# Attention masks as 64-row products on different quarters of the array, and a new order of the work at both layer ends

**Profiler page.** The page is one execution under the profiler, slowest core; times in us unless marked ns, Lnnn a source line. Parts: engine busy times, 40 slices in busy tenths (PEclk is TensorE's granted clock), DMA queues, the critical chain, the costliest instruction groups (busy, mean ns, idle before and its releaser), DMA issues.

```text
span 817.9 us, 22744 instructions
## 1 busy us (share of the span) xinstructions
PE 750.1 (92%) x8800; PEld 575.1 (70%) x8800; DVE 520.6 (64%) x1496; ACT 396.3 (48%) x738; POOL 404.9 (50%) x379
## 2 busy tenths in 40 slices
PE   4998988999999997989997999589999999998994
PEld 3887865676777666878873788357777777647884
DVE  6878875777777674788883455376666675633441
ACT  3455422877777763435420454146666644404441
POOL 3522341667666665643654133215555556842554
PEclk9999998999999997999999999899999998999998
DMA  8311880000000001300002111100000000022331
GB/s 275 106 42 32 309 261 1 2 2 2 2 2 2 2 3 46 110 27 27 14 14 83 35 49 48 68 1 4 4 3 2 4 2 3 22 84 37 43 42 10
DMA packets 20235, 37.36 MB, mean 46 GB/s; under 512 B 5033, under 2 KB 15026, under 8 KB 19618
## 3 DMA queue, kind: packets, MB, share of 16 engines
q1 hardware_dynamic: 14464, 29.44, 11.2%
q0 software_dynamic: 5072, 4.68, 2.9%
q10 hardware_dynamic: 594, 1.78, 0.6%
HBM read 30.16 MB, written 14.63 MB: 55 GB/s over the span
## 4 chain that ended last, share of the span: by engine, by line
PE 70%; DVE 11%; issue 8%; ACT 4%; DMA 3%; POOL 3%; SPq 1%; POOLq 0%; DVEq 0%; ACTq 0%
PE PS L1689 6%; PE PS L1487 6%; PE PS L1588 5%; PE PS L1488 4%; PE PS L2005 4%; PE PS L1489 4%; PE PS L1696 4%; PE PS L1779 4%; PE PS L1783 3%; PE PS L1986 3%; PE PS L1718 3%; PE PS L1988 3%; PE PS L1987 3%; PE PS L1483 2%; PE PS L1996 2%
## 5 line engine op out<-in xcount | busy, mean ns | idle before, releaser
L660 POOL TENSOR_TENSOR big<-stage,big 128x512 f16<-128x512 f32 x160 | 183.6, 1163 | 103.4 <-ACT stage L855 102.9
L851 ACT ACTIVATE big<-PS 128x512 f16<-128x512 f32 x160 | 95.7, 598 | 46.0 <-PE PS L1747 33.8
L1283 DVE TENSOR_REDUCE mpad<-PS 128x4 f16<-128x512 f32 x96 | 66.8, 697 | 59.5 <-PE PS L1724 47.5
L855 ACT ACTIVATE stage<-PS 128x512 f32<-128x512 f32 x160 | 96.1, 600 | 6.2 <-POOL big L660 6.0
L1689 PE MATMUL PS<-masksb,identb 128*128 128x512 bf16 x256 | 87.6, 388 | 3.1 <-DVE mpad L1283 1.1
L1588 PE MATMUL PS<-w,big 128*128 128x128 f32 x576 | 80.3, 283 | 9.6 <-DVE big L1173 9.4
L1588 PEld LDWEIGHTS PS<-w,big 128*128 128x128 f32 x576 | 72.2, 193 | 19.5 <-DVE big L1173 15.0
L1139 DVE SCALAR_TENSOR_TENSOR residual<-PS,cw,residual 128x128 f32<-128x128 f32 x288 | 80.5, 342 | 4.5 <-PE PS L1588 4.5
L798 ACT ACTIVATE big<-PS,b 128x512 f32<-128x512 f32 x72 | 49.3, 685 | 68.0 <-PE PS L1489 65.4
L1173 DVE SCALAR_TENSOR_TENSOR big<-PS,b,big 128x512 f32<-128x512 f32 x72 | 53.8, 748 | 31.6 <-ACT big L798 31.2
L498 POOL TENSOR_TENSOR rstd<-ve,halfpow 128x4 f32<-128x4 f32 (+1 forms) x32 | 28.3, 885 | 91.6 <-DVE ve L1253 56.6
(11 more groups left out here) (253 smaller groups left out, 1822.5 us busy)
## 6 DMA issues: line engine op xcount, KB each, us to landing
xs_dram<-in_c_zero SPq DMA_DIRECT2D x8, 1032.0 KB, 19.8
stage<-in_w SPq DMA_DIRECT2D x8, 512.0 KB, 3.7
last_row<-in_w_last SPq DMA_DIRECT2D x8, 512.0 KB, 3.7
q<-xs_dram SPq DMA_DIRECT2D x46, 64.5 KB, 1.8
v<-in_w SPq DMA_DIRECT2D x1, 2048.0 KB, 8.5
big<-in_wqk SPq DMA_DIRECT2D x2, 512.0 KB, 5.1
out_x<-residual SPq DMA_DIRECT2D x1, 1024.0 KB, 4.0
stage<-in_w ACTq DMA_DIRECT2D x1, 896.0 KB, 7.0
```

The costliest lines, as they stand in the source:

```text
L660: pool.tensor_tensor(prob16[1][:, at_r, :, :], prob[:, r % 2, :, :], prob16[0][:, at_r, :, :], ALU.subtract).then_inc(s["pl"], 1)
L851: act.activation(prob16[0][:, (NR * par + r) % 8, :, :], sc, ACT.Exp)
L855: act.activation(prob[:, r % 2, :, :], sc, ACT.Exp).then_inc(s["pf"], 1)
L1283: dve.tensor_reduce(dst, PS[:, r % 2, :].rearrange("p (g k) -> p g k", g=G), AX.X, ALU.max, negate=True).then_inc(s["mx"], 1)
```

**Starting point.**

- time, median of 3 runs: 827.57 us (825.3 to 827.98)
- profiled execution: 819.66 us, span 817.9 us
- granted TensorE clock, mean: 0.964
- TensorE busy: 750.1 us, 92%
- VectorE, ScalarE, GpSimd busy: 520.6, 396.3, 404.9 us
- chain that ended last: PE 70%, DVE 11%, issue 8%, ACT 4%
- L1689, the masks: 256 products of 128x512, 87.6 us
- L1696, the fills: 336 products of 128x224, 53.2 us
- L1483, `heat`: 176 products of 128x512, 49.6 us
- L660, GpSimd's split of the exponentials: 160, 183.6 us

**Task.**

```python
x = x + 0.5 * _L0_ffn_ref(_layernorm(x), ...)   # gated: 8 experts, top 2, and a shared one
x = x + _L0_attn_ref(_layernorm(x), ...)        # causal attention, 16 heads of 8, alibi
x = x + 0.5 * _L0_ffn_ref(_layernorm(x), ...)
x = x + 0.5 * _L1_ffn_ref(_layernorm(x), ...)   # routed: 8 experts, top 1
x = x + _L1_attn_ref(_layernorm(x), ...)        # banded attention, window 64
x = x + 0.5 * _L1_ffn_ref(_layernorm(x), ...)
# causal: att = softmax(q @ k.T / sqrt(8) + alibi + (-inf above the diagonal)) @ v
# banded: keys j of a block with c <= j < c + 64 for query c, the rest -inf
```

**Patch.** A mask becomes two products of 64 contraction rows, one for each half of the output partitions. Plain masks use rows 0 to 63 of the array, turned ones rows 64 to 127. For the half whose output rows lie elsewhere than its input rows, `masksb` gets four more planes with its halves exchanged. The statistics and normalised rows of the gated layer's first chunk move one step ahead, and what follows them moves within the last step. In the last banded step GpSimd issues six scatters where it issued ten, and the other four follow in the routed layer; the fills of the banded layer are placed elsewhere.

```diff
@@ GpSimd, last step of an attention layer
-                                if is_last(now) and n in heads and r in (1, 5, 7):
-                                    c = (1, 5, 7).index(r)
+                                if is_last(nxt) and n in heads and r == 9:
+                                    rstd_of(ph[heads[n]], 4 * nth[heads[n]], slice(0, CH))
+                                if is_last(now) and n in heads and r in (8, 10):
+                                    c = r // 2 - 3
                                     rstd_of(ph[heads[n]], 4 * nth[heads[n]] + c, slice(c * CH, (c + 1) * CH))
...
-                                    if 2 <= r < 6:
-                                        scatter(into, 0, range(r - 2, r - 1))
-                                    if r == 6:
-                                        scatter(into, 1, range(1))
+                                    if r in (4, 6):
+                                        scatter(into, 0, range(r // 2 - 2, r // 2 - 1))
                                     if r == 7:
-                                        scatter(into, 1, range(1, CH))
-                                        scatter(into, 2, range(2))
+                                        scatter(into, 0, range(2, CH))
+                                        scatter(into, 1, range(2))
@@ GpSimd, routed layer
-                    scatter(n, 2, range(2, CH) if m else range(CH))
+                    if m:
+                        scatter(n, 1, range(2, CH))
+                    scatter(n, 2)
                     scatter(n, 3)
@@ ScalarE
-                act.activation(masksb[:], masks, ACT.Copy).then_inc(s_consta, 1)
+                act.activation(masksb[:, 0:4, :], masks, ACT.Copy).then_inc(s_consta, 1)
+                for out_, in_ in ((slice(0, WIN), slice(WIN, P)), (slice(WIN, P), slice(0, WIN))):
+                    act.activation(masksb[out_, 4:8, :], masks[in_], ACT.Copy).then_inc(s_consta, 1)
...
-                                if r == 7:
-                                    first_rows(heads[n])
+                                if r == 5:
+                                    first_high(heads[n])
+                                if r == 8:
+                                    first_turned(heads[n])
@@ VectorE
+                            if now and is_last(nxt) and n in heads:
+                                if r == 4:
+                                    statistics_of(heads[n], 0)
+                                if r == 8:
+                                    first_normalised(heads[n])
                             if is_last(now) and n in heads:
                                 into = heads[n]
-                                if r == 0:
-                                    statistics_of(into, 0)
-                                if r == 2:
-                                    first_normalised(into)
-                                if r == 3:
-                                    statistics_of(into, 1)
-                                if r == 5:
-                                    statistics_of(into, 2)
-                                if r == 6:
+                                if r == 1:
                                     first_low(into)
+                                if r in (2, 5):
+                                    statistics_of(into, 1 if r == 2 else 2)
+                                if r == 7:
+                                    largest(into, 0)
                                 if r == 8:
-                                    largest(into, 0)
-                                if r == 9:
                                     without_two(into, 0)
                                     chosen(into, 0)
-                                if r == 11:
+                                if r == 10:
                                     weights(into, 0)
@@ TensorE
-                        pe.matmul(PS[:, bank, :].rearrange("p (g k) -> p g k", g=G), identb[:],
-                                  masksb[:, which, :].unsqueeze(1).broadcast_to([P, G, P]),
-                                  start=True, stop=False, skip_group_check=True)
+                        src = bank // 2
+                        rows = slice(src * WIN, (src + 1) * WIN)
+                        for dst in range(2):
+                            out_ = slice(dst * WIN, (dst + 1) * WIN)
+                            pe.matmul(PS[out_, bank, :].rearrange("p (g k) -> p g k", g=G), identb[rows, rows],
+                                      masksb[rows, which + 4 * (src != dst), :].unsqueeze(1).broadcast_to([WIN, G, P]),
+                                      start=True, stop=False, skip_group_check=True)
...
-                                    fill(FILL[kind] + (2 if r == 2 and not causal else 0))
+                                    fill(FILL[kind] + (not causal and r >= 6))
                             if nxt:
                                 scores_open(*nxt, r)
+                            if now and nxt and r == 0 and not causal:
+                                heat(1, 6)
...
                             if is_last(now) and n in heads:
-                                if r == 4:
+                                if r == 0:
                                     turned_rows(heads[n], 0)
-                                if r == 7:
+                                if r == 6:
                                     gate_logits(heads[n], 0)
...
-                    heat(HEAT["chunk"], 2)
+                    heat(HEAT["chunk"] - 4 * m, 2)
```

More of the change, by code:

```diff
@@ L99, in macaron @@
         identb = sb("identb", [P, P], BF16)
-        masksb = sb("masksb", [P, 4, P], BF16)
+        masksb = sb("masksb", [P, 8, P], BF16)
         tri = sb("tri", [P, P])
@@ L761, in exponentials_of, with first_high @@
                 act.activation(r8[1][:, 0:CH, :], r8[0][:, 0:CH, :], ACT.Exp).then_inc(s["ex"], 1)
-            def first_rows(n):
+            def first_high(n):
                 s, m = ph[n], nth[n]
@@ L767, in first_rows, with first_turned @@
                 act.activation(xh_of(m, 0), PS[:, 0, :], ACT.Copy).then_inc(s["xh"], 1)
+            def first_turned(n):
+                s, m = ph[n], nth[n]
                 act.wait_ge(s["xl0"], m + 1)
@@ L786, in _ @@
                     else:
-                        first_rows(n)
+                        first_high(n)
+                        first_turned(n)
                     if n == 0:
@@ L1482, in heat @@
                 for _ in range(count):
-                    pe.matmul(PS[:, bank, :], identb[:], masksb[:].rearrange("p a c -> p (a c)"), start=True, stop=True)
+                    pe.matmul(PS[:, bank, :], identb[:], masksb[:, 0:4, :].rearrange("p a c -> p (a c)"),
+                              start=True, stop=True)
             def mm3(out_, wh, wl, xh, xl, stop=True):
@@ L1522, in rank @@
                 pe.wait_ge(s["oh"], 4 * m + c + 1)
-                pe.wait_ge(s_consta, 5)
+                pe.wait_ge(s_consta, 7)
                 if c:
@@ L1654, in _ @@
                     pe.wait_ge(ld["const"], 16 * len(LOADS["const"]))
-                    pe.wait_ge(s_consta, 4)
+                    pe.wait_ge(s_consta, 6)
                     pe.wait_ge(ld["a0"], 16 * len(LOADS["a0"]))
@@ L1696, in fill @@
                             pe.matmul(PS[:, 7, 2 * H * (HD + 1):], identb[:],
-                                      masksb[:].rearrange("p a c -> p (a c)")[:, 0:512 - 2 * H * (HD + 1)],
+                                      masksb[:, 0:4, :].rearrange("p a c -> p (a c)")[:, 0:512 - 2 * H * (HD + 1)],
                                       start=True, stop=True)
```

**Forecast.** TensorE was taken to bound both attention layers. Masks saving 13.4 us, less 1.5 for the filler, with 6 and 1 us from the layer ends, made about 20 us, of which 15 were kept: 812 us, between 804 and 823.

**Effect.** Change in run time: +11.7%.

The changed kernel takes 934.8 us, the median of four runs (920.53 to 941.63), against 827.78 before (825.3 to 830.25). Two of its four runs, 941.15 and 941.63 us at a mean granted clock of 0.80, are over 1.5% slower than its fastest, and the ratio is of the other two, 920.53 and 928.44 us at 0.83 and 0.82, to the kernel before: 1.117, with a 95% interval of 1.107 to 1.127, or some 97 us. The profiled execution took 928.44 us, with a span of 926.6 us and a mean granted clock of 0.816 where it was 0.964.

The account below looks back on a forecast made before the run.

Parts of the forecast that it names:

- The second mask of a pair costs 0.21 us, and all four halves of a pair pass in the time of one mask: Both attention layers: one mask product keeps TensorE 0.38 us, two 0.59; half-width products on different array columns run at once.
- 64 pairs at 0.21 us save 13.4 us, and a mask that stands alone gains nothing: Plain and turned masks standing together, 28 places in the causal layer and 36 in the banded one: 13.4 us saved.
- The new filler in seven banded steps costs 1.5 us: Banded layer: the filler added in seven steps gives 1.5 us of the saving back; the moved small fills cancel.
- The end of the causal layer gives 6 us: Last causal step: first rows prepared a step earlier remove TensorE's 2.96 us wait for ScalarE and some 3 us of slow stretch.
- The end of the banded layer gives 1 us: Last banded step, where TensorE waits 1.02 us for GpSimd: fewer scatters and four heating products less give 1 us in sum.
- The strongest way to the other side: Attention layers: half-array masks and fewer fills lower the clock; six stretches, 24 us against 15, end at 836 us; slower 0.09.

**Why the prediction was wrong.**

The forecast was 812 us, between 804 and 823, with 0.85 for faster; the time is 934.8 us. The step that failed is the clock: the sum counted every product inside the attention layers at full clock and had no term for what the 64-row masks do to it.

**The main cause is TensorE's clock.** With mask products that use only 64 of the array's 128 rows, the granted clock drops from 1.00 to 0.50 (from 2.4 to 1.2 GHz) for most of the causal layer, parts of the banded one and its end, though TensorE is hardly idle there: a causal step takes 33.77 us for 21.37. The first fall, beside waits at 138 us, is in both kernels; the old one is back at full clock at 142 us, the changed one at 237 us. A later one, at 268 us, comes after 30 us with 29.56 busy. With the masks alone put back to whole products the kernel took 821.59 us at a clock of 0.969; with nothing but the 64-row masks in the old kernel it took 920.79 us at 0.817. With the same split over all 128 rows it took 844.66 us at 0.949, and with all masks on the lower 64 rows, where plain and turned ones no longer overlap, 1021.52 us at 0.730. With the 64-row masks kept and 18 to 24 more whole-array fills in each step it took 874.45 us at 0.923. It is the rows in use, then, not the split, nor the overlap, nor the order at the layer ends. Four of these five times are single runs, but each lies 46 us or more from every run of the kernel that it is compared with, and the runs of one kernel spread over 21 us at most. How the products' rows are counted toward the clock, and why some banded steps of the same kernel stay at 1.00, stays open.

The Trainium skill, "TensorE: Matmul & The Clock Gate", Part 1, says that the clock gate is set by how busy the engine has been. The traces agree that there are two levels and that the clock also falls beside waits. But busy in the profile's sense does not suffice: here 33.77 of 33.77 us are busy at 0.50.

**The second mask of a pair costs 0.21 us, and all four halves of a pair pass in the time of one mask: right.** At full clock a pair takes 0.34 us to the scores, 0.52 before, and a lone mask of the old kernel takes 0.31.

**64 pairs at 0.21 us save 13.4 us, and a mask that stands alone gains nothing: wrong.** This term missed two prices. One is that of the split: behind products of the whole array the masks start about 0.10 us later (0.40 us behind three fills, 0.30 before), so that a pair there gains 0.08 us and a lone mask loses 0.12. The Trainium skill, "TensorEngine Tiling (Array Packing)", Tiling Modes, states that changing the tiling mode drains the engine. The traces agree with it: the 0.10 us come where a change of mode is added, and behind products of 32 rows, where the old kernel had a change too, the masks start 0.18 us after them, 0.19 before.

The other price is that of the new filler. It was put between the two masks of one pair in each of the seven banded steps, so that the banded layer has 29 pairs and not 36: a step has four pairs and eight lone masks. At that place alone the 64-row masks take 0.35 us more than whole ones (1.98 against 1.63 us from the value products to the scores). At full clock a banded step grows by 0.45 us in all (20.83 with the 64-row masks, 20.38 with whole ones). An estimate from these numbers: with the filler elsewhere, and the pair gaining its 0.08 us, the step would be about even, 0.02 us longer; no run tried it. In a causal step gain and price cancel: 21.35 against 21.37 us, once the fills are taken off. The 13.4 us are about nothing in the causal layer and a loss of some 3 us over seven banded steps.

**The new filler in seven banded steps costs 1.5 us: right for its own time.** With whole masks a banded step is 0.20 us longer than before, 1.4 us in seven. What it does to the pair around it was not in the sum.

**The end of the causal layer gives 6 us: right in kind, too large.** With whole masks, and everything else of the change kept, the wait of 2.96 us for ScalarE is gone, but the stretch behind it stays partly slow (clock 0.68 from 310 to 320 us with whole masks, 0.54 before). It gives 3.9 us.

**The end of the banded layer gives 1 us: wrong.** With whole masks it takes 5.3 us more, with 9.9 us of idle time for 5.8; one wait of TensorE for VectorE's choice of experts is 2.84 us long, where the longest of that kind was 0.58, and the clock is low behind it (0.55 from 710 to 720 us, 0.83 before). The step ahead of it is 2.8 us shorter, so that 2.5 us remain lost. Together with the causal end and the filler, the change without its masks comes out even: a ratio of 0.999 (0.994 to 1.003).

**The strongest way to the other side was the right one, at the wrong size.** It named half-array masks and a falling clock, and priced them as six separate low stretches of 4 us each, after one such stretch of the old kernel. Most of the causal layer stayed at the low level instead, where a step at the low level costs 12.4 us more, and 63.3 us were lost by the start of the layer's last step. The chance given to any slower time was 0.09.

**What to carry to other kernels.**

Before a product that only sets up a bank or keeps the engine at work is made smaller, ask what it does for the clock: in a layer that TensorE bounds, a whole-array product may be worth more than the time it takes. Count the changes of tile shape as well as the products, since the masks of a pair took 0.18 us less here and every added change cost about 0.10. Look also at what a new filler stands between: here it parted two products that were to run at once, for 0.35 us. And when a low clock is a possible outcome, price the case that it stays low through a whole stage, at twice that stage's TensorE time, not as a number of short dips.

**What the runs showed of the hardware that was not expected.**

- The clock can stay at its lower level with no idle time in the profile: 100.00 us busy out of 100 us at 0.50, from 270 to 370 us of the changed kernel:

```profile
270.00:370.00 100.00, 100.00 (x1016) 62.99 (x1015) 45.65 (x92) 47.69 (x92) 43.00 (x40) 0.50 0.01 1
```

- Extra work can be faster: 24 more fills of 0.095 us in a causal step and 18 in a banded one took the time from between 920.53 and 941.63 us to 874.45 us, in one run.
- Two masks, each as two halves of 64 columns, passed at once only where they lay on different rows: a pair takes 0.34 us to the scores with one mask on rows 0 to 63 and the other on 64 to 127, 0.55 with both on rows 0 to 63, 0.55 to 0.58 with both over 128 rows, and 0.52 whole.
